# Flamingo decoder block on one core: the queries' stack written by DMA, with a new order of the maxima, and five smaller edits beside it

## Chip, core and metric

The kernel runs on one core of a Trainium2 chip. The metric is the device time in microseconds of one execution. TensorE (PE) multiplies matrices into PSUM, VectorE (DVE) and ScalarE (ACT) do elementwise work and evacuate PSUM, GpSimd (POOL) works on SBUF alone, and SyncE (SP) issues the DMAs here, one after the other in its own program order.

## What is computed

Four layers, each a gated cross-attention and a gated feed-forward, on x of shape (2, 256, 256) with a context of (2, 512, 256):

```python
x = x + tanh(g_xattn[1]) * L1_xattn(layernorm(x), ctx, ctx)   # 16 heads of 16, causal
x = x + tanh(g_ffn[1])   * L1_ffn(layernorm(x), ...)          # routed experts
x = x + tanh(g_xattn[2]) * L2_xattn(layernorm(x), ctx, ctx)   # linear attention
x = x + tanh(g_ffn[2])   * L2_ffn(layernorm(x), ...)          # self attention of 16 heads, then experts
x = x + tanh(g_xattn[3]) * L3_xattn(layernorm(x), ctx, ctx)   # 16 query heads on 4 key heads
x = x + tanh(g_ffn[3])   * L3_ffn(layernorm(x), ...)          # experts

scores = einsum('bhqd,bhkd->bhqk', qh, kh) / sqrt(16)         # L1_xattn and L3_xattn
out = einsum('bhqk,bhkd->bhqd', softmax(scores), vh)
```

In L3 every linear layer is quantised: with gamma the largest magnitude of the whole output y, it gives clip(y * 127 / (gamma + 1e-5)).

## The kernel before, in words

The stages run one after the other (make_plan), each with its own instruction stream on PE, ACT, DVE, POOL and SP; semaphores order them. The change touches six places.

**small_head_attention** (line 1129) is called for L1 (tiles named l1x, causal) and L3 (l3x, not causal). For accuracy each query and key is split into three bf16 parts (split_parts, lines 1081 to 1084, four DVE operations for each half k of the features, so 8 of the 16 heads), and the parts are stacked along the contraction: q_stack has for each head 6 strips of 16 rows (Q_PARTS), 96 rows in all, and three further rows for the negated row maxima. k_stack holds the keys in the same way and was filled by DMAs in an earlier stage (stack_keys, line 1124: one DMA moves one strip of 16 partitions).

The queries' stack is made on PE and ACT: for each head three matmuls with a 0/1 matrix stack_sel pick the rows of the three parts (stack, line 1216) and ACT copies the 96 x 512 result to q_stack (line 1323). Beside that run the plain scores (plain_scores, line 1232), 128 queries by up to 512 keys of one head, whose row maxima DVE takes (maxima, line 1355). In the causal call each has a mask matmul (line 1236) and half of them are 384 wide. For the first batch entry two heads go in one step (16 steps in four PSUM banks); the 32 steps of the second entry use banks 6 and 7. When all 16 steps of the first entry are done, split_maxima cuts the negated maxima in three bf16 parts, turn_maxima (line 1244) transposes them on PE, keep_maxima (line 1327) copies them on ACT, and SP sends them with three DMAs (line 1197) to the last three rows of q_stack. Eight plain steps of the second entry run meanwhile.

Then come 32 units (b, g, kt): turned_scores (line 1261) computes the transposed scores of 4 heads against 128 keys, with the maxima subtracted by the three extra rows; ACT takes the exponential (line 1338); mix (line 1279) multiplies by the values; after four units DVE copies the result to outT (line 1385). The remaining 24 plain steps lie in the first 8 units, three in each. At the end turn-out transposes of all four token tiles (line 1312) are followed by the division on DVE (line 1389).

**ffn_stage** (line 792): POOL computes the remainders of the first two weight tiles (cut, line 978), after the norm's root (line 280) and, in L3 alone, after the root of the router (line 710). **l2_self_attention** (line 1662): POOL does the same for its first weights (line 1855). Both may run while DVE writes the normalised h (lines 311, 314). **L3Context** (line 2011) puts its values in PSUM bank 7. **l3_output** (line 2206): DVE takes the largest magnitude of each partition (line 2250), POOL reduces over the partitions with partition_all_reduce (line 2238), and DVE scales (lines 2252 to 2256).

```python
for h in range(3):
    stack(h)
for n in range(PAIRS):
    plain_scores(n)
    if n + 3 < H:
        stack(n + 3)
pe.wait_ge(q_kept.sem, q_kept.at(H))
turn_maxima(0)
for n in range(PAIRS, PAIRS + FIRST):
    plain_scores(n)
turned_scores(0)
```

Of the kernel before, what the change touches and what calls it, by code (L numbers as in the profile page):

```python
# [19 lines left out]
ALU = mybir.AluOpType  # L20
# [9 lines left out]
P = 128  # L30
# [761 lines left out]
def ffn_stage(nc, c, d, name, norm, residual=None, beside=None, context=None):  # L792
# [11 lines left out]
    with ExitStack() as ctx:  # L804
# [170 lines left out]
        def _(pool):  # L975
# [153 lines left out]
def small_head_attention(nc, c, name, qT, values, kv_heads, causal, finish, norm=None, beside=None, after=None):  # L1129
# [5 lines left out]
    KTILES = CTX // P  # L1135
    ps = c.ps
    with ExitStack() as ctx:
# [9 lines left out]
        m_rest, m_parts = sb("m_rest", [P, TT, H]), sb("m_parts", [P, TT, 3, H], BF16)  # L1147
        m_turned = sb("m_turned", [3 * H, T], BF16)
        probsT = sb("probsT", [P, 3, 4 * S])
        outT, inv = sb("outT", [P, G, T]), sb("inv", [P, TT, H])  # L1150
        m_bf = ps[:, 6, :].bitcast(BF16)


        PAIRS, FIRST = H, 8
        STEPS = PAIRS + 2 * H
        EACH = 3
        LAST = (2 * H - FIRST) // EACH
        between = {n: range(PAIRS + FIRST + EACH * n, PAIRS + FIRST + EACH * (n + 1)) for n in range(LAST)}

        def plain_step(n):  # L1160

            if n < PAIRS:
                return 0, n % 2, 2 * (n // 2), 2, 2 * (n % 2)
            return 1, (n - PAIRS) // H, (n - PAIRS) % H, 1, 6 + n % 2
        q_split, head_stacked, q_kept = sem("q_split", KT), sem("head_stacked", H), sem("q_kept", H)
        scored, maxed = sem("scored", STEPS), sem("maxed", STEPS)
        m_split, m_transposed, m_kept = sem("m_split", B), sem("m_transposed", B), sem("m_kept", B)
        m_stacked = [sem("m_stacked0", 48), sem("m_stacked1", 48)]
        units = [(b, g, kt) for b in range(B) for g in range(G) for kt in range(KTILES)]
        scoredT, exped, mixed = sem("scoredT", len(units)), sem("exped", len(units)), sem("mixed", len(units))  # L1170
        kept, turned = sem("kept", B * G), sem("turned", TT)
# [6 lines left out]
        if norm is not None:  # L1178
            @block.gpsimd
            def _(pool):  # L1180
                norm.gpsimd(pool)
                if beside is not None:
                    beside.fill(pool)
                    pool.wait_ge(q_split.sem, q_split.at(KT))
                    beside.bias_l2_values(pool)

        def span(kt):
            return (P, P) if causal and kt == KTILES - 1 else (0, S)

        @block.sync  # L1190
# [13 lines left out]
        def _(pe):  # L1204
# [6 lines left out]
            def stack(h):  # L1211
                pe.wait_ge(q_split.sem, q_split.at(h // 8 + 1))
                if h >= 2:
                    pe.wait_ge(q_kept.sem, q_kept.at(h - 1))
# [3 lines left out]
                last.then_inc(head_stacked.sem, 1)  # L1218

            def plain_scores(n):  # L1220
                b, half, h0, heads, bank = plain_step(n)
                if n < PAIRS:
                    pe.wait_ge(q_kept.sem, q_kept.at(h0 + heads))
                if n >= PAIRS:
                    pe.wait_ge(m_kept.sem, m_kept.at(1))
                if n >= 2 and n - PAIRS not in (0, 1):
                    pe.wait_ge(maxed.sem, maxed.at(n - 1))
                width = 3 * P if causal and half == 0 else CTX
                q0 = b * S + half * P
                for i in range(heads):  # L1230
                    h = h0 + i
                    last = nc.tensor.matmul(ps[:, bank + i, 0:width], q_stack[0:STACK, h, q0:q0 + P],  # L1232
                                            k_stack[0:STACK, h * kv_heads // H, b * CTX:b * CTX + width],
                                            start=True, stop=not causal)
                    if causal:
                        last = nc.tensor.matmul(ps[:, bank + i, width - P:width], c.ident_bf[:], c.mask_q[:],  # L1236
                                                start=False, stop=True)
                last.then_inc(scored.sem, 1)

            def turn_maxima(b):  # L1240
                pe.wait_ge(m_split.sem, m_split.at(b + 1))
                pe.wait_ge(maxed.sem, maxed.at((PAIRS, STEPS)[b]))
                for t in (2 * b, 2 * b + 1):
                    last = nc.tensor.transpose(m_bf[0:3 * H, (t % 2) * P:(t % 2 + 1) * P],
                                               m_parts[:, t].rearrange("p a h -> p (a h)"), c.ident_bf[:])
                last.then_inc(m_transposed.sem, 1)

            def turned_scores(n):
                b, g, kt = units[n]
                if n < 2:  # L1250
                    pe.wait_ge(maxed.sem, maxed.at(PAIRS))
                else:
# [18 lines left out]
            def mix(n):  # L1271
                b, g, kt = units[n]
                pe.wait_ge(exped.sem, exped.at(n + 1))
                if kt == 0 and n >= 2 * KTILES:
# [10 lines left out]
            for h in range(3):  # L1285
                stack(h)
            for n in range(PAIRS):
                plain_scores(n)
                if n + 3 < H:
                    stack(n + 3)  # L1290
            pe.wait_ge(q_kept.sem, q_kept.at(H))
            turn_maxima(0)
            for n in range(PAIRS, PAIRS + FIRST):
                plain_scores(n)
            turned_scores(0)
            for n in range(len(units)):
                plain = between.get(n, ())
                if n + 1 < len(units):
                    turned_scores(n + 1)
                for p in plain[0:1]:  # L1300
                    plain_scores(p)
                mix(n)
                for p in plain[1:]:
                    plain_scores(p)
                if n == LAST:
                    turn_maxima(1)
                if beside is not None and n == 3 * LAST - 4:
                    beside.sum_means(pe)
            for t in range(TT):
                pe.wait_ge(kept.sem, kept.at(len(units) // KTILES))  # L1310
                for g in range(G):
                    last = nc.tensor.transpose(ps[:, t, g * P:(g + 1) * P], outT[:, g, t * P:(t + 1) * P], c.ident[:])
                last.then_inc(turned.sem, 1)
# [1146 lines left out]
```

## Time and profile before

| | us |
|---|---|
| median of three runs | 929.46 (927.97 to 929.95) |
| the profiled execution | 930.0 |
| its span, first to last instruction | 928.2 |
| PE busy | 783.2 (84%) |
| DVE, ACT, POOL busy | 542.2, 292.9, 241.3 |
| mean granted TensorE clock | 0.92 of full speed |

All intervals below are of the profiled execution; what lies outside the span is 1.8 us. Busy shares are averages over stages with different limits, so the chain of waits is read first, and in it the two calls of small_head_attention, which lie at about 151 to 247 us and 704 to 809 us. A line of the chain has the start, the length and what ran. SPq rows are DMA issues: start, length of the instruction on SP, line, destination and source.

### The profile page before, as it was taken

The numbers are of one execution on the slowest core, as the hardware profiler recorded it, in microseconds if no ns is written. First come the engines' busy times: TensorE is split into PE (matmuls) and PEld (weight loads), VectorE is DVE, ScalarE is ACT, GpSimd is POOL, SyncE is SP. The second block draws the span as 40 slices with busy tenths as digits, with TensorE's granted clock in tenths as the row PEclk, the third lists the DMA queues.
The fourth block names the chain that finished last, engine by engine and source line by source line (L and its number), as shares of the span: only waits on it lengthen the run. The fifth ranks groups of instructions, "written<-read, shape, count | busy, mean of one in ns | idle before, by whom it ended". The sixth has DMA issues, their size and how long they took to land.

```text
span 928.2 us, 13128 instructions
## 1 busy us (share of the span) xinstructions
PE 783.2 (84%) x4554; PEld 583.9 (63%) x4583; DVE 542.2 (58%) x1158; ACT 292.9 (32%) x499; POOL 241.3 (26%) x142
## 2 busy tenths in 40 slices
PE   6898795899889999369999994899996779737997
PEld 3666685444578866258888883788884323325886
DVE  5677875873465561545656656555555875256555
ACT  1233230436533202133434322233320336513331
POOL 3504350100144225032223301245530000013451
PEclk9999998979989999779999998799997779956999
DMA  9601355000222002331111002132220000002210
GB/s 321 166 4 48 65 83 72 1 2 3 91 84 85 23 1 52 106 132 46 46 46 45 11 1 70 43 93 85 85 79 6 0 2 2 1 23 68 85 51 23
DMA packets 23115, 52.24 MB, mean 56 GB/s; under 512 B 3235, under 2 KB 7715, under 8 KB 23075
## 3 DMA queue, kind: packets, MB, share of 16 engines
q1 hardware_dynamic: 23075, 51.71, 20.2%
q8 instruction: 25, 0.41, 0.2%
q14 instruction: 15, 0.12, 0.0%
HBM read 49.01 MB, written 2.49 MB: 55 GB/s over the span
## 4 chain that ended last, share of the span: by engine, by line
PE 72%; DVE 19%; issue 3%; ACT 3%; POOL 2%; DMA 0%; DVEq 0%; ACTq 0%; POOLq 0%
PE ps L893 20%; PE ps L902 10%; PE ps L1279 3%; PE ps L1261 3%; PE ps L1818 3%; PE ps L1232 3%; PE ps L1781 3%; DVE l3x_top L1355 2%; PE ps L1807 2%; PE ps L1734 2%; PE ps L1216 2%; PE ps L1736 2%; PE ps L1735 2%; PE ps L352 2%; PE ps L1519 2%
## 5 line engine op out<-in xcount | busy, mean ns | idle before, releaser
L978 POOL TENSOR_TENSOR l2f_w_rest<-slots,l2f_w_top 128x768 fp32r<-128x768 f32 x25 | 52.5, 2104 | 65.7 <-ACT l2f_w_top L934 51.2
L1855 POOL TENSOR_TENSOR l2a_w_rest<-l2a_w,l2a_w_top 128x1536 fp32r<-128x1536 f32 (+1 forms) x16 | 38.0, 2375 | 116.5 <-ACT l2a_w_top L1882 115.8
L352 PE MATMUL ps<-ident,h 128*128 128x128 f32 x80 | 17.6, 386 | 58.2 <-DVE h L314 36.7
L352 PEld LDWEIGHTS ps<-ident,h 128*128 128x128 f32 x80 | 13.6, 203 | 61.2 <-DVE h L314 29.3
L893 PE MATMUL ps<-h_top,l2f_w_top 128*128 128x512 f32 x100 | 44.9, 449 | 0.0
L978 POOL TENSOR_TENSOR l0f_w_rest<-slots,l0f_w_top 128x768 fp32r<-128x768 f32 x16 | 32.1, 2016 | 47.7 <-ACT l0f_w_top L934 47.7
L1355 DVE TENSOR_REDUCE l3x_top<-ps 128x1 f32<-128x512 f32 (+1 forms) x48 | 39.1, 864 | 9.0 <-PE ps L1232 8.8
L978 POOL TENSOR_TENSOR l3f_w_rest<-slots,l3f_w_top 128x768 fp32r<-128x768 f32 x16 | 32.9, 2063 | 35.8 <-ACT l3f_w_top L934 32.1
L1023 DVE TENSOR_TENSOR l2f_acted<-l2f_acted,ps 128x512 f32<-128x512 f32 x25 | 17.2, 688 | 42.5 <-PE ps L893 42.5
L1355 DVE TENSOR_REDUCE l1x_top<-ps 128x1 f32<-128x384 f32 (+3 forms) x48 | 35.7, 776 | 10.7 <-PE ps L1236 10.4
L1967 DVE COPY l_kT<-ps 128x384 f32<-128x384 f32 x32 | 16.4, 553 | 42.3 <-PE ps L1793 42.3
L893 PE MATMUL ps<-h_rest,l2f_w_top 128*128 128x512 f32 x100 | 40.4, 404 | 0.0
L893 PE MATMUL ps<-h_top,l2f_w_rest 128*128 128x512 f32 x100 | 39.9, 399 | 0.0
L934 ACT CAST l2f_w_top<-slots 128x768 fp32r<-128x768 f32 x25 | 20.7, 835 | 59.9 <-PE ps L902 50.5
L1338 ACT ACTIVATE l3x_probsT<-ps 128x1024 f32<-128x1024 f32 x32 | 32.7, 1024 | 19.0 <-PE ps L1261 16.5
L978 POOL TENSOR_TENSOR l1f_w_rest<-slots,l1f_w_top 128x768 fp32r<-128x768 f32 x14 | 29.0, 2081 | 26.4 <-ACT l1f_w_top L934 26.4
L1338 ACT ACTIVATE l1x_probsT<-ps 128x1024 f32<-128x1024 f32 (+1 forms) x32 | 28.8, 916 | 22.3 <-PE ps L1261 12.4
L1902 ACT ACTIVATE l_kT<-ps,l2a_bias 128x128 f32<-128x128 f32 x64 | 26.1, 420 | 26.1 <-DVE l2a_bias L1950 26.1
L902 PE MATMUL ps<-l2f_w_top,l2f_hid_top 128*128 128x256 f32 x100 | 28.9, 289 | 3.1 <-DVE l2f_hid_rest L1033 3.1
L893 PE MATMUL ps<-h_top,l3f_w_top 128*128 128x512 f32 x64 | 29.4, 459 | 0.3 <-POOL l3f_w_rest L978 0.3
L1781 PE MATMUL ps<-l2a_kT,l2a_qT 128*128 128x256 f32 (+1 forms) x128 | 29.0, 348 | 0.0
L902 PE MATMUL ps<-l2f_w_rest,l2f_hid_top 128*128 128x256 f32 x100 | 28.7, 287 | 0.0
(478 smaller groups left out, 2355.6 us busy)
## 6 DMA issues: line engine op xcount, KB each, us to landing
slots<-in_moe_w SPq DMA_DIRECT2D x55, 384.0 KB, 3.1
l2a_w<-in_l2a_w SPq DMA_DIRECT2D x8, 768.0 KB, 4.4
k_stack<-in_fp_w SPq DMA_DIRECT2D x8, 384.0 KB, 12.0
k_stack<-l0x_k_bounce SPq DMA_DIRECT2D x12, 256.0 KB
l2a_w<-in_l2a_w SPq DMA_DIRECT2D x8, 256.0 KB, 3.1
z<-in_fp_s SPq DMA_DIRECT2D x4, 384.0 KB
k_stack<-in_fp_s SPq DMA_DIRECT2D x4, 384.0 KB
l0x_k_bounce<-l0x_k_parts SPq DMA_DIRECT2D x3, 512.0 KB, 4.1
```

Of the source, the lines that this page charges most:

```text
L352: last = self.nc.tensor.transpose(self.c.ps[:, k, t * P:(t + 1) * P], piece, self.c.ident[:])
L893: last = nc.tensor.matmul(ps[:, 2 * parity + part, :], a[:, slot, at:at + P], b[:, k, :], start=k == 0 and b is h_top and a is w_top, stop ...
L902: last = nc.tensor.matmul(ps[:, 4 + t // 2, (t % 2) * D:(t % 2 + 1) * D], a[:, slot % 2, t * P:(t + 1) * P], b[:, slot, 4 * P:4 * P + D], ...
L978: nc.gpsimd.tensor_tensor(w_rest[:, slot, :], slots[:, slot, :], w_top[:, slot, :], ALU.subtract)\
L1232: last = nc.tensor.matmul(ps[:, bank + i, 0:width], q_stack[0:STACK, h, q0:q0 + P], k_stack[0:STACK, h * kv_heads // H, b * CTX:b * CTX + ...
L1261: last = nc.tensor.matmul(ps[:, bank, at:at + nq], k_stack[0:STACK_M, h * kv_heads // H, b * CTX + kt * P:b * CTX + (kt + 1) * P], q_stack ...
L1279: last = nc.tensor.matmul(ps[32 * r:32 * r + 32, 4 + g % 2, q0:q0 + nq], values[:, b * KTILES + kt, h * kv_heads // H, :], probsT[:, n % 3 ...
L1338: nc.scalar.activation(probs, scores, ACT.Exp, scale=HD ** -0.5).then_inc(exped.sem, 1)
L1355: V.tensor_reduce(top[:, 2 * b + half, h0:h0 + heads], ps[:, bank:bank + heads, 0:width], AX.X, ALU.max)\
L1781: nc.tensor.matmul(to, qT[:, q0:q0 + P], kT[:, b * S:b * S + (half + 1) * P], start=True, stop=False)
L1818: last = nc.tensor.matmul(ps[:, ACC + t // 2, (t % 2) * D:(t % 2 + 1) * D], a[:, t * P:(t + 1) * P], b[:, phase // 2 % 2, at:at + D], star ...
L1855: nc.gpsimd.tensor_tensor(w_rest[:, slot, lo:hi], w[:, slot, lo:hi], w_top[:, slot, lo:hi], ALU.subtract).then_inc(cut.sem, 2)
```

## The change

In small_head_attention the selection matmuls and ACT's copies go. SP writes q_stack: for each half k of the features 6 strips times 8 heads, 48 DMAs of 16 partitions x 512 bf16, 96 in all. The split of half 1 moves from DVE to POOL. The plain scores are single steps of one head in banks 6 and 7, ordered by groups of four heads: 16 steps (groups 0 and 1 of the first batch entry, all from half 0) ahead of the units, then two in each of 24 units. Maxima are split, transposed, copied and sent (three DMAs) for each group, eight times. The transposes and divisions of the first two token tiles move between the units 28 and 29. Beside that: POOL's first cuts wait for the normalised h, and in the ffn the router's root goes behind them; L3Context's values go to bank 3; l3_output reduces over the partitions with a transpose and a matmul on PE and a DVE reduction between them.

```diff
@@ ffn_stage, POOL
                 norm.gpsimd(pool)
-                router.gpsimd(pool)
+                pool.wait_ge(norm.normed.sem, norm.normed.at(TT))
                 for j in range(2):
                     cut(j, j)
+                router.gpsimd(pool)
@@ small_head_attention
-        PAIRS, FIRST = H, 8
-        STEPS = PAIRS + 2 * H
-        EACH = 3
+        STEPS = 8 * GROUPS
+        AHEAD = 16
+        PLAIN_UNITS = (STEPS - AHEAD) // 2
+        def plain_step(p):
+            return p // 32, p % 2, 4 * (p // 8 % G) + p % 8 // 2, 6 + p % 2
...
+            pool.wait_ge(q_split.sem, q_split.at(1))
+            split_parts(pool, nc.gpsimd, c.pool_own, qT[:, 1, :], [q_parts[:, i, 1, :] for i in range(3)],
+                        rest[:, 1, :]).then_inc(q_split.sem, 1)
...
         @block.sync
         def _(sp):
             if beside is not None:
                 beside.load(sp)
-            for b in range(B):
-                sp.wait_ge(m_kept.sem, m_kept.at(b + 1))
+            for k in range(KT):
+                sp.wait_ge(q_split.sem, q_split.at(k + 1))
+                for row, part in enumerate(Q_PARTS):
+                    for head in range(8):
+                        sp.dma_start(q_stack[row * HD:(row + 1) * HD, 8 * k + head, :],
+                                     q_parts[head * HD:(head + 1) * HD, part, k, :]).then_inc(q_stacked[k].sem, 16)
+            for i in range(GROUPS):
+                b, g = i // G, i % G
+                sp.wait_ge(m_kept.sem, m_kept.at(i + 1))
                 for part in range(3):
-                    sp.dma_start(q_stack[STACK + part:STACK + part + 1, :, b * S:(b + 1) * S],
-                                 m_turned[part * H:(part + 1) * H, b * S:(b + 1) * S]).then_inc(m_stacked[b].sem, 16)
+                    sp.dma_start(q_stack[STACK + part:STACK + part + 1, 4 * g:4 * g + 4, b * S:(b + 1) * S],
+                                 m_turned[4 * part:4 * part + 4, i % 2, :]).then_inc(m_stacked[i % 2].sem, 16)
...
-            def stack(h):
...
-                for part in range(3):
-                    last = nc.tensor.matmul(ps[0:STACK, 4 + h % 2, :], c.stack_sel[:, h % 8, part, :],
-                                            q_parts[:, part, h // 8, :], start=part == 0, stop=part == 2)
+            def plain_scores(p):
+                b, half, h, bank = plain_step(p)
+                if p in (0, AHEAD):
+                    pe.wait_ge(q_stacked[h // 8].sem, q_stacked[h // 8].at(768))
+                if p >= 2:
+                    pe.wait_ge(maxed.sem, maxed.at(p - 1))
...
             def turned_scores(n):
-                if n % 16 == 0:
-                    pe.wait_ge(m_stacked[b].sem, m_stacked[b].at(48))
+                if kt == 0:
+                    pe.wait_ge(m_stacked[i % 2].sem, m_stacked[i % 2].at(48 * (i // 2 + 1)))
...
+            for p in range(AHEAD):
+                plain_scores(p)
+                if p == 10:
+                    turn_maxima(0)
             turned_scores(0)
             for n in range(len(units)):
                 if n + 1 < len(units):
                     turned_scores(n + 1)
+                if n < PLAIN_UNITS:
+                    plain_scores(AHEAD + 2 * n)
                 mix(n)
+                if n < PLAIN_UNITS:
+                    plain_scores(AHEAD + 2 * n + 1)
+                if n % KTILES == 0 and n // KTILES + 1 < GROUPS:
+                    turn_maxima(n // KTILES + 1)
...
+                if n in (PLAIN_UNITS + 4, PLAIN_UNITS + 5):
+                    pe.wait_ge(maxed.sem, maxed.at(STEPS))
+                    if beside is not None:
+                        pe.wait_ge(beside.mean_ready.sem, beside.mean_ready.at(4))
+                    turn_out(n - PLAIN_UNITS - 4)
+            for t in (2, 3):
+                turn_out(t)
@@ small_head_attention, ACT
-            for h in range(H):
-                act.wait_ge(head_stacked.sem, head_stacked.at(h + 1))
-                nc.scalar.copy(q_stack[0:STACK, h, :], ps[0:STACK, 4 + h % 2, :]).then_inc(q_kept.sem, 1)
...
+                if n % KTILES == 2 and n // KTILES + 1 < GROUPS:
+                    keep_maxima(n // KTILES + 1)
@@ l2_self_attention, POOL
             norms[1].gpsimd(pool, root_only=True)
+            pool.wait_ge(norms[1].normed.sem, norms[1].normed.at(TT))
             rest(0, 0, 0, QKV, qkv_top, qkv_cut)
@@ L3Context
-                last = T_.matmul(ps[:, 7, t * 64:(t + 1) * 64], c.ctxT[:, k, t * P:(t + 1) * P],
+                last = T_.matmul(ps[:, 3, t * 64:(t + 1) * 64], c.ctxT[:, k, t * P:(t + 1) * P],
@@ l3_output
+            pe.wait_ge(reduced.sem, reduced.at(1))
+            nc.tensor.transpose(ps[0:1, 5, 0:P], largest[:], c.ident[:]).then_inc(row_turned.sem, 1)
+            pe.wait_ge(row_reduced.sem, row_reduced.at(1))
+            nc.tensor.matmul(all_largest, c.l3_small["ones"][0:1, :], row_largest[:], start=True, stop=True)\
+                .then_inc(spread.sem, 1)
...
-            pool.wait_ge(reduced.sem, reduced.at(1))
-            nc.gpsimd.partition_all_reduce(all_largest[:, 0:1], largest[:, 0:1], P, bass.bass_isa.ReduceOp.max)\
-                .then_inc(all_reduced.sem, 1)
...
+            dve.wait_ge(row_turned.sem, row_turned.at(1))
+            V.tensor_reduce(row_largest[:], ps[0:1, 5, 0:P], AX.X, ALU.max).then_inc(row_reduced.sem, 1)
+            dve.wait_ge(spread.sem, spread.at(1))
```

## Rows read from the trace of the kernel before

**Rows 1.** The page: the span, and the chain's shares by engine.

```profile
span 928.2 us, 13128 instructions
...
PE 72%; DVE 19%; issue 3%; ACT 3%; POOL 2%; DMA 0%; DVEq 0%; ACTq 0%; POOLq 0%
```

**Rows 2.** The chain in the L1 attention: start, length, what ran.

```profile
161.22 0.70 DVE l1x_q_parts L1084
...
191.34 1.71 PE ps L1261 x8
...
216.05 1.03 ACT l1x_probsT L1338
...
230.78 1.03 ACT l1x_probsT L1338
...
241.29 1.97 PE ps L1312 x16
```

**Rows 3.** The chain in the L3 attention.

```profile
725.41 0.70 DVE l3x_q_parts L1084
...
757.00 1.71 PE ps L1261 x8
...
765.11 0.68 PE ps L1232 x2
...
778.74 0.54 PE ps L1261 x4
...
802.86 0.56 PE ps L1261 x4
...
805.23 0.44 DVE l3x_outT L1385
...
808.56 0.44 DVE z L2271
```

**Rows 4.** PE's groups, L1 attention: operation, count, busy us, mean ns, idle before.

```profile
L1216 PE MATMUL ps<-l1x_q_parts,stack_sel 128*96 128x512 bf16 x48 | 14.0, 413 | 3.3 <-DVE l1x_q_parts L1084 3.3
```

**Rows 5.** SP's DMA issues in order of time: start, length, line, count.

```profile
107.41 2.82 SPq L1124 DMA_DIRECT2D k_stack<-l0x_k_bounce  x6
...
215.06 1.77 SPq L1197 DMA_DIRECT2D l1x_q_stack<-l1x_m_turned  x3
...
568.95 0.34 SPq L852 DMA_DIRECT2D l2f_sel<-in_sel  x1
```

**Rows 6.** The view of tile l1x_q_stack: time from issue to landing.

```profile
DMA to landing us min/median/max: 1.8/1.9/1.9
```

**Rows 7.** The view of tile l1x_top: the maxima, ns shortest, median, longest.

```profile
L1355 DVE TENSOR_REDUCE l1x_top<-ps x48: 548/691/1226, 166.2 to 211.0; 128x1 f32<-128x384 f32 x16, 128x1 f32<-128x512 f32 x16, 128x2 f32<-128x768 f32 x8, 128x2 f32<-128x1024 f32 x8
```

**Rows 8.** ACT in order of time: the copy of the maxima.

```profile
185.86 0.37 ACT L1327 COPY l1x_m_turned<-ps 48x256 bf16<-48x256 bf16 x1 [4.72 <-PE ps L1244]
```

**Rows 9.** DVE's normalised rows: line 311 in two stages, line 314 undisturbed.

```profile
L311 DVE TENSOR_SCALAR h<-z,l2a_norm_rstd x4: 341/342/3501, 394.3 to 398.2; 128x256 f32<-128x256 f32 x4
L311 DVE TENSOR_SCALAR h<-z,l2f_norm_rstd x4: 342/1113/1892, 572.5 to 576.4; 128x256 f32<-128x256 f32 x4
...
389.70 1.38 DVE L314 TENSOR_SCALAR z<-x,l2z_norm_moments,l2z_norm_rstd 128x256 f32<-128x256 f32 x4 [1.16 <-POOL l2z_norm_rstd L280]
```

**Rows 10.** POOL in order of time, start of the L2 experts.

```profile
572.45 3.61 POOL L978 TENSOR_TENSOR l2f_w_rest<-slots,l2f_w_top 128x768 fp32r<-128x768 f32 x2
```

**Rows 11.** The chain from L3's output into its experts.

```profile
822.42 1.23 DVE l3o_largest L2250
...
824.34 0.17 DVE l3o_scale L2252
...
830.17 1.64 issue
...
840.95 1.79 POOL l3f_w_rest L978
```

**Rows 12.** PE's view of line 2064: a matmul with four columns.

```profile
L2064 PE MATMUL ps<-l_sums,l_ones x2: 253/263/273, 227.4 to 227.5; 128*128 128x4 f32 x2
```

More of the change, by code:

```diff
@@ L1135, in small_head_attention @@
     KTILES = CTX // P
+    GROUPS = B * G
     ps = c.ps
@@ L1228, in plain_scores @@
                 width = 3 * P if causal and half == 0 else CTX
                 q0 = b * S + half * P
[L1230 to L1237, printed above, removed]
@@ L1238, in plain_scores @@
-                last.then_inc(scored.sem, 1)
[L1240 to L1245, printed above, removed]
+                last = nc.tensor.matmul(ps[:, bank, 0:width], q_stack[0:STACK, h, q0:q0 + P],
+                                        k_stack[0:STACK, h * kv_heads // H, b * CTX:b * CTX + width],
+                                        start=True, stop=not causal)
@@ new lines, in plain_scores, with turn_maxima @@
+                if causal:
+                    last = nc.tensor.matmul(ps[:, bank, width - P:width], c.ident_bf[:], c.mask_q[:],
+                                            start=False, stop=True)
+                last.then_inc(scored.sem, 1)
+            def turn_maxima(i):
+                pe.wait_ge(m_split.sem, m_split.at(i + 1))
+                if i >= 2:
+                    pe.wait_ge(kept.sem, kept.at(i - 1))
+                for half in range(2):
+                    last = nc.tensor.transpose(m_bf(i)[:, half * P:(half + 1) * P],
+                                               m_parts[:, i % 2, half].rearrange("p a h -> p (a h)"), c.ident_bf[:])
@@ L1283, in mix, with turn_out @@
                 last.then_inc(mixed.sem, 1)
[L1285 to L1294, printed above, removed]
+            def turn_out(t):
+                pe.wait_ge(kept.sem, kept.at(G * (t // 2 + 1)))
+                for g in range(G):
+                    last = nc.tensor.transpose(ps[:, out_bank(t), g * P:(g + 1) * P], outT[:, g, t * P:(t + 1) * P],
+                                               c.ident[:])
+                last.then_inc(turned.sem, 1)
@@ L1347, in _, with maxima @@
                 norm.ready(dve)
-            for k in range(KT):
-                split_parts(dve, V, own, qT[:, k, :], [q_parts[:, i, k, :] for i in range(3)], rest[:, k, :])\
-                    .then_inc(q_split.sem, 1)
-            def maxima(n):
-                b, half, h0, heads, bank = plain_step(n)
+            split_parts(dve, V, own, qT[:, 0, :], [q_parts[:, i, 0, :] for i in range(3)], rest[:, 0, :])\
+                .then_inc(q_split.sem, 1)
+            def maxima(p):
+                b, half, h, bank = plain_step(p)
@@ new lines, in place @@
+            def place(t):
+                dve.wait_ge(turned.sem, turned.at(t + 1))
+                heads = ps[:, out_bank(t), :].rearrange("p (h e) -> p h e", h=H)
+                settle(dve, own, V.reciprocal(inv[:, t, :], heads[:, :, HD]))
+                finish(dve, own, t, heads[:, :, 0:HD], inv[:, t, :].unsqueeze(2).broadcast_to([P, H, HD]))
+            for p in range(AHEAD):
+                maxima(p)
+                if p % 8 == 7:
+                    split_maxima(p // 8)
+            for n, (b, g, kt) in enumerate(units):
+                if n < PLAIN_UNITS:
+                    maxima(AHEAD + 2 * n)
+                    maxima(AHEAD + 2 * n + 1)
+                    if kt == KTILES - 1:
+                        split_maxima(n // KTILES + 2)
+                if beside is not None and n == PLAIN_UNITS:
@@ L1380, in _ @@
                     beside.sums_of_weights(dve)
-                if beside is not None and n == 3 * LAST - 2:
+                if beside is not None and n == PLAIN_UNITS + 2:
                     beside.means(dve)
+                if n in (PLAIN_UNITS + 4, PLAIN_UNITS + 5):
+                    place(n - PLAIN_UNITS - 4)
                 if kt == KTILES - 1:
```

142 lines of the change are left out of this document (52 added, 90 removed).

## The prediction

> **What bounds the kernel now.** The first view is the page's chain of waits: 72% of the span is PE's, 19% DVE's, and DMA has no share [rows 1]. So a DMA is hidden today, and one that comes onto the chain is a new cost. The next view is that chain inside the two attentions. In L1 the first half of the queries is split at 161.92 (161.22 + 0.70), the transposed scores start at 191.34 and the last mix is copied at 241.29 [rows 2]. The 29.4 us ahead of the transposed scores are PE's: selection matmuls, 48 with 14.0 us busy [rows 4], plain scores and their maxima. In L3 the same points are 726.11, 757.00 and 805.67 [rows 3]. The reader is to see that nothing there waits for SP. The third view is SP's issues in order of time: how long one DMA holds SP's queue [rows 5].
>
> **The queries' stack.** Removed per attention are 48 selection matmuls and 16 copies; added are 96 DMAs on SP. PE's first plain score waits for the first 48, and the transposed scores wait for the maxima of group 0, whose three DMAs stand on the same queue behind all 96. So the start of the transposed scores is fixed by SP: split + 96p + what the three DMAs take, with p the time from one issue to the next. Two rows give p. Six strips of 16 partitions into k_stack took 2.82 us: (2.82 + 0.04) / 6 = 0.477, taking 0.04 for the gap. Three DMAs from SBUF to SBUF took 1.77 us, 0.60 each [rows 5]. The new DMA has the first one's shape (16 partitions, plain runs) and the second one's ends. I take 0.50, nearer to the first, which is the longer series of the same strips, and keep both as bounds; below both, a lone issue took 0.34 [rows 5], so 0.37 with a gap is the least I read anywhere. The landing of 1.9 us [rows 6] comes once, since three DMAs issued 0.6 us apart each landed in 1.8 to 1.9: landings overlap.
>
> With p = 0.50 the first 48 end at 185.9, land at 187.8, and the 16 plain steps at some 0.7 us (a maximum is 0.55 or 0.69 [rows 7]) end near 200. SP is busy to 209.9; the three DMAs of group 0 go out 0.6 us apart and the last lands 1.2 + 1.9 = 3.1 us later, at 213.0. That is 21.7 us after 191.34. In L3: 726.11 + 48 + 3.1 = 777.2, 20.2 us after 757.00. Sum: **+41.9 us** (192p - 54.1). POOL's split of half 1 hides behind SP's first 48 DMAs; if SP were faster than some 0.15 us it would show. Nothing else is queued behind SP at that time.
>
> **The units.** From there to the end of the mixes L1 takes 49.95 us today. Of that, plain-free units cost (230.78 - 216.05) / 12 = 1.23 us each [rows 2]. In L3, 22 such starts lie from 778.74 to 802.86, so 24.12 / 21 = 1.15 each, and a plain step adds 0.68 / 2 = 0.34 on PE [rows 3]; for L1's, half of them narrower but with a mask, I take 0.30. After the change all 48 remaining steps lie in the units, where 24 lie now: L1 32 x 1.23 + 48 x 0.30 = 53.8, L3 36.8 + 16.3 = 53.1 against 48.7 today. Eight transposes of maxima add some 0.3 each (a small matmul took 0.26 [rows 12]), 2.4. So +6.2 and +6.8. DVE has two maxima of 0.55 to 0.69 in a unit of 1.8 to 1.9 us and does not bind. Each group's maxima pass ACT's copy (0.37 [rows 8]) and three DMAs (3.1): 3.5 us between transpose and use. Three units cover that where they hold plain scores; the last group has shorter units, so I add 2 us per attention (bounds 0 and 8, a stall of about 1 us at each group). Below, the units could gain back all of it if the PE time seen in the chain is partly waiting: 0. **+17 us** together.
>
> **The end of the attention.** Two tiles are divided inside the units. In L3 two of four divisions, each 0.65 us of the stretch 806.40 to 809.0 which ends in [rows 3], leave the path, and PE takes a microsecond of transposes into the units: -0.3. In L1 PE's matmuls for L3's context follow the transposes, and all 16 stay on PE: 0. The other bank costs nothing: its last reader is done by then.
>
> **POOL's cuts behind the normalised h.** Four operations of line 311 need 4 x 0.342 = 1.38, as line 314's four did, but one took 3.50 in the self attention and one 1.89 with a second slow one in the experts [rows 9], while POOL's first cuts ran from 572.45 [rows 10]. The stretches were 4.3 and 4.2 us, so 2.9 us each are lost. After the change h comes 2.9 us earlier and the cuts start 1.4 us later, ahead of PE's first use in both stages. In the self attention I take -2.9. In the experts the cuts now lie beside DVE's evacuation: between 0 and one blocked operation given back, I take -2.4; in L1 the first cut starts after h already, 0.
> The Trainium skill (SBUF — State Buffer, Who interferes with whom) says that a DVE operation with two SBUF inputs is blocked for the whole of a GpSimd operation that reads SBUF. The 3.50 of [rows 9] agrees in kind. By that rule up to one of the two cuts in 3.61 us, 1.8, would come back in each of the L2 and L3 expert stages, 983 becoming 985.
>
> **L3's output.** From the end of the reduction (823.65) to DVE's next operation 0.69 us pass [rows 11]; instead come two small PE operations (0.26 each by the nearest row [rows 12]), a DVE reduction of 128 columns (about 0.3) and four handovers of about 0.15: 1.4, so +0.7. But POOL's next root started 1.64 us late with nothing to wait for [rows 11]; without the reduction on POOL I take that away. PE's first matmul then waits for its router scores rather than for the cut that ends at 842.74. Together -0.6 (bounds -1.6 and +1.5). All cuts and the output: **-5.9 us**.
>
> **The sum.** 41.9 + 17 - 0.3 - 5.9 = +52.7 us. The profiled execution took 930.0, 0.5 above the median; 930.0 + 52.7 = **983 us**, and the median would be judged against 929.5. A measurement of this kernel can tell about 0.2% from no change.
>
> **The rivals.** *Faster, by cheap issues.* The whole sum is 192p - 43.3, zero at p = 0.226. If so many small DMAs in a row leave SP faster than that, the stack is hidden, and PE is spared 14 us of selection per attention [rows 4]. At p = 0.1 the first 48 land 6.7 us after the split, and the 16 plain steps with two splits of maxima, some 13 us, bind: the transposed scores start at 181.6 and 745.8, 9.7 and 11.2 us sooner. With +17, -0.3 and -5.9 that gives 920, with the units' term at 0 903. For it: a strip is only 16 KB. Against: even the lone issue of 0.34 [rows 5] is half as long again as the 0.226 at which it turns. Chance 0.04.
> *Less slow, by the shortest issue.* At p = 0.37 the sum is +27.7, with the units at 0 +11: 941 to 958. Against: only issues after a long wait were that short. Chance 0.07.
> *Much slower, DMAs one after the other.* If each had to land before the next starts, p is 1.9 and the sum +321: 1251. Against: the overlapped landings [rows 6]. Chance 0.03.
> The Trainium skill (DMA: Bandwidth & Descriptors, Anatomy of one DMA) fits about 2.0 us plus the bytes to one DMA, there from GpSimd's queue. By that rule without overlap the time would be this rival's; [rows 6] agrees with the 2 us of one, not with adding them up.
> *That the order alone sets the time*, as a stall at every group: the bound of 8 us per attention, 995; it lies in the main case.
>
> **How the numbers follow.** The main case, p between 0.477 and 0.60, has 0.85. With p = 0.477 and the units at 0 it gives 961; with 0.60 and 8 us more in the units 1010. The range 957 to 1010 takes that in and the edge of the short issue. Faster 0.04, same 0.01, slower 0.95.
>
> **What would show it.** SP's issues: 96 into q_stack in a row, 0.48 to 0.60 apart. The first plain score about 26 us after the split of half 0, the first transposed scores about 51 us after it, PE idle ahead of both, with DMA or SP's queue named as releaser. Units of 1.8 to 1.9 us with plain scores. Line 311's operations at 0.34. No late root after L3's output. Issues under 0.23 us, or transposed scores at 195 in L1, would make the forecast wrong in sign.

## The result, and the profile after

The changed kernel takes 1013.3 us (median of 4 runs, 1010.3 to 1015.7) against 928.7: a ratio of 1.091, 95% interval 1.087 to 1.0945. The profiled execution took 1010.3 us, 80.3 more than the profiled one of before. Slower was forecast, but by 52.7 us, and the end of the range, 1010, is 3 us below the median.

The page of the changed kernel: span, chain by engine, chain by line.

```profile
span 1008.5 us, 13218 instructions
...
PE 36%; DVE 7%; SPq 7%; issue 5%; DMA 1%; POOL 1%; ACT 1%; DVEq 0%; POOLq 0%; ACTq 0%
PE ps L893 12%; PE ps L902 6%; SPq L1204 6%; PE ps L1828 2%; PE ps L1791 2%; PE ps L1817 2%; PE ps L1744 2%; PE ps L1746 2%; PE ps L1745 2%; DMA l3x_q_stack<-l3x_m_turned 1%; PE ps L352 1%; PE ps L880 1%; PE ps L1261 1%; DVE l2a_mix_top L1984 1%; DVE l2a_mix_rest L1986 1%
```

This chain can be followed back only to 435 us, so it holds L3's attention and not L1's, and its shares can't be set beside those of [rows 1] one by one. It has one new entry: SP's queue, 7% of the span, and in it L1204, the queries' DMAs, with 6%. SP in order of time, start and length, L1 and then L3:

```profile
162.83 61.22 SPq L1204 DMA_DIRECT2D l1x_q_stack<-l1x_q_parts  x96
224.09 53.28 SPq L1210 DMA_DIRECT2D l1x_q_stack<-l1x_m_turned  x24
...
761.96 61.97 SPq L1204 DMA_DIRECT2D l3x_q_stack<-l3x_q_parts  x96
823.97 55.60 SPq L1210 DMA_DIRECT2D l3x_q_stack<-l3x_m_turned  x24
```

61.22 / 96 = 0.638 us from one issue to the next, the one number that matters most here. The view of tile l1x_q_stack (ns shortest, median, longest; first and last start; the last line is PE's idle time in us until these DMAs had landed) and, from the same view of l3x_q_stack, the transposed scores of L3:

```profile
L1261 PE MATMUL ps<-l1x_q_stack,k_stack x128: 219/272/421, 227.1 to 283.5; 99*128 99x256 bf16 x96, 99*128 99x128 bf16 x32
L1204 SPq DMA_DIRECT2D l1x_q_stack<-l1x_q_parts x96: 512/589/807, 162.8 to 223.5; - x96
...
L1232 PE MATMUL ps<-k_stack,l1x_q_stack x64: 326/389/634, 195.1 to 272.4; 96*128 96x384 bf16 x32, 96*128 96x512 bf16 x32
...
  DMA l1x_q_stack<-l1x_q_parts: 35.4, 1
```

```profile
L1261 PE MATMUL ps<-l3x_q_stack,k_stack x128: 269/272/421, 827.0 to 885.4; 99*128 99x256 bf16 x128
```

The first half of the queries is split at 162.8 in L1 and 761.9 in L3. Plain scores start 32.3 and 31.8 us later, transposed scores 64.3 and 65.1 us later, where the chain of [rows 2, 3] gives 29.4 and 30.9. PE sat idle 35.4 us until the DMAs had landed. What it did meanwhile is seen in the windows of the changed kernel, from the split to the first plain score, to the first transposed one, and to the last copy (length, then busy time of PE, PEld, DVE, ACT, POOL with the number of operations, the granted clock, DMA's share and GB/s):

```profile
162.80:195.10 32.30, 0.00 (x0) 0.01 (x1) 0.00 (x0) 0.00 (x0) 7.63 (x5) 0.50 0.09 25
195.10:227.10 32.00, 9.79 (x35) 2.66 (x36) 10.77 (x24) 1.65 (x2) 0.00 (x0) 0.50 0.09 25
227.10:285.40 58.30, 53.83 (x568) 28.39 (x568) 40.22 (x95) 33.57 (x43) 0.00 (x0) 0.96 0.02 4
```

All engines but POOL are idle for 32 us. PE's granted clock is 0.50 (1.2 GHz) until the transposed scores start and 0.96 on average behind that, so 2.4 GHz nearly throughout. Outside the attentions, four lines of DVE's and POOL's order around L3's output, and the views of lines 339 and 311:

```profile
903.48 1.22 DVE L2264 TENSOR_REDUCE l3o_largest<-l3o_y 128x1 f32<-128x1024 f32 x1
...
906.12 0.16 DVE L2268 TENSOR_SCALAR l3o_scale<-ps 128x1 f32<-128x1 f32 x1 [0.68 <-PE ps L2248]
...
911.77 0.17 DVE L307 TENSOR_SCALAR l3f_norm_var<-l3f_norm_moments 128x4 f32<-128x4 f32 x1
...
912.02 1.01 POOL L280 TENSOR_TENSOR l3f_norm_rstd<-l3f_norm_var,minus_half 128x4 f32<-128x4 f32 x1 [12.94 <-DVE l3f_norm_var L307]
```

```profile
L339 DVE TENSOR_TENSOR h_rest<-hT,h_top x3: 1114/1475/1774, 296.9 to 916.9; 128x512 fp32r<-128x512 f32 x3
...
L311 DVE TENSOR_SCALAR h<-z,l2a_norm_rstd x4: 345/346/354, 435.0 to 435.8; 128x256 f32<-128x256 f32 x4
L311 DVE TENSOR_SCALAR h<-z,l2f_norm_rstd x4: 345/345/354, 609.3 to 610.1; 128x256 f32<-128x256 f32 x4
```

The end reduction takes 906.12 - 904.70 = 1.42 us in place of 0.69, the root follows its variance at once, and line 311 is no longer held up as in [rows 9].

Where the 80.3 us came from, by the same points in both traces: 0.9 lies ahead of the first edit; then

| term | forecast | measured | of it |
|---|---|---|---|
| stack, both attentions | +41.9 | +69.1 | 34.9 in L1, 34.2 in L3 |
| units | +17 | +20.7 | 8.4 in L1, 12.3 in L3 |
| end of the attentions | -0.3 | -3.1 | 1.9 in L1, 1.2 in L3 |
| POOL's cuts, L3's output | -5.9 | -7.3 | 6.5 between the attentions, 0.8 behind L3's |

For before, the starts of the transposed scores are those of the chain's rows; the instructions themselves begin 0.2 us earlier, at 191.13 and 756.80, which would move 0.4 us from the units to the stack.

### The profile page after: what moved, and what is told of

Its sections match the earlier page's. It is cut to its first block, busy times and chain, and to the rows that moved or that the text cites. A ratio compares the mean times of both kernels' runs of the same rounds, so it can differ in the third digit from the quotient of the medians.

```text
span 1008.5 us, 13218 instructions
## 1 busy us (share of the span) xinstructions
PE 766.0 (76%) x4514; PEld 573.2 (57%) x4514; DVE 546.9 (54%) x1231; ACT 279.9 (28%) x479; POOL 248.0 (25%) x149
## 4 chain that ended last, share of the span: by engine, by line
PE 36%; DVE 7%; SPq 7%; issue 5%; DMA 1%; POOL 1%; ACT 1%; DVEq 0%; POOLq 0%; ACTq 0%
PE ps L893 12%; PE ps L902 6%; SPq L1204 6%; PE ps L1828 2%; PE ps L1791 2%; PE ps L1817 2%; PE ps L1744 2%; PE ps L1746 2%; PE ps L1745 2%; DMA l3x_q_stack<-l3x_m_turned 1%; PE ps L352 1%; PE ps L880 1%; PE ps L1261 1%; DVE l2a_mix_top L1984 1%; DVE l2a_mix_rest L1986 1%
## 5 line engine op out<-in xcount | busy, mean ns | idle before, releaser
L1358 DVE TENSOR_REDUCE l3x_top<-ps 128x1 f32<-128x512 f32 x64 | 42.9, 689 | 64.1 <-PE ps L1232 63.4
L1358 DVE TENSOR_REDUCE l1x_top<-ps 128x1 f32<-128x384 f32 x64 | 38.8, 622 | 65.1 <-PE ps L1236 65.0
L978 POOL TENSOR_TENSOR l2f_w_rest<-slots,l2f_w_top 128x768 fp32r<-128x768 f32 x25 | 52.7, 2110 | 64.6 <-ACT l2f_w_top L934 52.4
L1232 PE MATMUL ps<-k_stack,l3x_q_stack 96*128 96x512 bf16 x64 | 29.1, 459 | 41.1 <-DMA l3x_q_stack<-l3x_q_parts 39.0
L1232 PE MATMUL ps<-k_stack,l1x_q_stack 96*128 96x384 bf16 x64 | 26.1, 416 | 37.9 <-DMA l1x_q_stack<-l1x_q_parts 35.4
L352 PE MATMUL ps<-ident,h 128*128 128x128 f32 x80 | 17.0, 382 | 48.0 <-DVE h L314 32.3
L1232 PEld LDWEIGHTS ps<-k_stack,l3x_q_stack 96*128 96x128 bf16 x64 | 6.4, 101 | 60.2 <-issue 42.5
L1024 DVE TENSOR_TENSOR l2f_acted<-l2f_acted,ps 128x512 f32<-128x512 f32 x25 | 17.2, 687 | 41.9 <-PE ps L893 41.9
L1261 PE MATMUL ps<-l3x_q_stack,k_stack 99*128 99x256 bf16 x128 | 20.9, 290 | 23.7 <-DMA l3x_q_stack<-l3x_m_turned 23.7
L934 ACT CAST l2f_w_top<-slots 128x768 fp32r<-128x768 f32 x25 | 20.7, 835 | 60.2 <-PE ps L902 50.8
L1232 PEld LDWEIGHTS ps<-k_stack,l1x_q_stack 96*128 96x128 bf16 x64 | 6.4, 101 | 53.7 <-issue 38.6
L1261 PE MATMUL ps<-l1x_q_stack,k_stack 99*128 99x256 bf16 (+1 forms) x128 | 21.2, 269 | 20.3 <-DMA l1x_q_stack<-l1x_m_turned 20.3
```

Of the source, the lines that this page charges most:

```text
L352: last = self.nc.tensor.transpose(self.c.ps[:, k, t * P:(t + 1) * P], piece, self.c.ident[:])
L934: nc.scalar.copy(w_top[:, slot, :], slots[:, slot, :]).then_inc(top_ready.sem, 1)
L978: nc.gpsimd.tensor_tensor(w_rest[:, slot, :], slots[:, slot, :], w_top[:, slot, :], ALU.subtract)\
L1232: last = nc.tensor.matmul(ps[:, bank, 0:width], q_stack[0:STACK, h, q0:q0 + P], k_stack[0:STACK, h * kv_heads // H, b * CTX:b * CTX + widt ...
L1261: last = nc.tensor.matmul(ps[:, bank, at:at + nq], k_stack[0:STACK_M, h * kv_heads // H, b * CTX + kt * P:b * CTX + (kt + 1) * P], q_stack ...
L1358: V.tensor_reduce(top[:, 2 * b + half, h:h + 1], ps[:, bank, 0:width], AX.X, ALU.max)\
```

## The experiments

The edits are shown shortened: semaphores and unchanged arguments are left out.

**What one issue costs.** 84 DMAs in seven forms stand behind the end of the kernel before, 12 of each:

```
+ for i in range(12): sp.dma_start(k[16:32, 1+i, 0:512], k[0:16, 0, 0:512])
+ for i in range(12): sp.dma_start(probe[i], k[0:16, 0, 0:512])
+ for i in range(12): sp.dma_start(k[16:32, 1+i, 0:512], probe[i])
...
+ for i in range(12): act.dma_start(k[32:48, 1+i, 0:512], k[0:16, 0, 0:512])
```

> The kernel before with 84 DMAs behind its end, 12 each of seven forms; their time at the end is not of interest, the duration of one issue is. Forms on SyncE's queue: 16 rows of 1 KB from on-chip memory to on-chip memory; the same to DRAM; the same from DRAM; 16 rows of 64 bytes on-chip to on-chip; 96 rows of 1 KB on-chip to on-chip; 1 row of 1 KB; and, beside the last, 16 rows of 1 KB on-chip to on-chip on ScalarE's queue. Theory (two on-chip ends make the issue longer, bytes and rows do not): 0.59 us on-chip to on-chip for all of 16, 1 and 16 short rows, about 0.43 us where one end is DRAM. Rival (rows set it): 1 row far below 0.5 us, 96 rows far above 0.6 us. Rival (a queue that is full sets it): the first of 12 about 0.43 us and the later ones longer. On ScalarE about the same as on SyncE.

The views of the seven lines: 16 rows of 1 KB on-chip to on-chip, to DRAM, from DRAM, then on-chip to on-chip 16 rows of 64 bytes, 96 rows of 1 KB, 1 row of 1 KB, and the first form on ScalarE's queue.

```profile
L2366 SPq DMA_DIRECT2D k_stack<-k_stack x12: 551/589/591, 925.3 to 932.2; - x12
L2369 SPq DMA_DIRECT2D probe_rows<-k_stack x12: 354/420/422, 934.0 to 939.0; - x12
L2372 SPq DMA_DIRECT2D k_stack<-probe_rows x12: 303/420/422, 940.6 to 945.5; - x12
L2375 SPq DMA_DIRECT2D k_stack<-k_stack x12: 507/589/590, 947.2 to 954.4; - x12
L2378 SPq DMA_DIRECT2D k_stack<-k_stack x12: 533/595/597, 956.1 to 963.0; - x12
L2381 SPq DMA_DIRECT2D k_stack<-k_stack x12: 512/589/605, 965.1 to 972.0; - x12
L2388 ACTq DMA_DIRECT2D k_stack<-k_stack x12: 597/611/777, 965.1 to 972.3; - x12
```

On SP the medians fall into two groups, 0.59 to 0.60 with both ends on-chip and 0.42 with one end in DRAM; from 1 to 96 rows and from 1 KB to 96 KB on-chip hardly anything changes (0.589 to 0.595). So the rivals by rows and by a full queue fall. The shortest of a group is below its median, and the issues stand some 0.04 apart: (932.2 - 925.3) / 11 = 0.63 is the price in a long series. The kernel before showed it already. This is its view of line 1197, the maxima's DMAs, which also have both ends on-chip:

```profile
L1197 SPq DMA_DIRECT2D l1x_q_stack<-l1x_m_turned x6: 502/589/640, 186.2 to 216.2; - x6
```

The strips of line 1124 in [rows 5] come from DRAM (l0x_k_bounce); their median in that trace is 0.43.

**The same 96 from DRAM.** The parts go to DRAM first (3 stores a half) and are read back by one head and part at a time.

```
+ sp.dma_start(bounce[part, k], q_parts[:, part, k, :])
- q_parts[head * HD:(head + 1) * HD, part, k, :]
+ bounce[part, k, head * HD:(head + 1) * HD]
```

> As the run with 18 DMAs, but the reading back is by one head and part at a time: 96 DMAs per attention from DRAM into the stack, plus 6 stores. Theory (the price of an issue is set by its two ends, 0.63 us a piece between on-chip ends and 0.45 where one end is DRAM, as in the probe): 96 x 0.45 + 2 x 3.5 for the stores = 50 us, transposed scores 53 us after the split in place of 64.3 and 65.1, total about 988 us; the group of DMAs has a median of 0.42 us. Rival (in this place an issue costs 0.59 whatever its ends): about 1017 us.

The view of l1x_q_stack in this run:

```profile
L1266 PE MATMUL ps<-l1x_q_stack,k_stack x128: 219/272/421, 217.8 to 274.1; 99*128 99x256 bf16 x96, 99*128 99x128 bf16 x32
L1209 SPq DMA_DIRECT2D l1x_q_stack<-l1x_q_bounce x96: 302/420/472, 167.4 to 214.3; - x96
```

993.7 us (one run). The split ends at 164.6, so the transposed scores come 53.2 us after it (54.4 in L3), as expected; 0.42 is the price of the ends in place too. The total is 6 above what I expected.

**Two queues.** ScalarE, idle there, issues the odd heads' 48:

```
+ def stack_heads(eng, first): ... for head in range(first, 8, 2): eng.dma_start(...)
+ stack_heads(sp, 0)
+ stack_heads(act, 1) 
```

> The changed kernel with the same 96 DMAs of each attention split between two queues: SyncE issues the even heads' 48, ScalarE (idle there) the odd heads' 48. Nothing else changes. Theory (the issue of one queue is the limit: 96 x 0.638 = 61.3 us): each queue needs 48 x 0.638 = 30.6 us, the maxima's DMAs follow, and the first transposed scores start about 34 us after the split of the queries' first half in place of 64.3 and 65.1 us; total about 950 us (1010 less 2 x 30). Rival (the transfers themselves, or the paths that the queues share, are the limit): the 96 still take 61 us, total about 1010 us. Rival (the group order is what is late): the stack is ready at 31 us but the transposed scores do not start before 50 us, total above 980 us.

```profile
L1264 PE MATMUL ps<-l1x_q_stack,k_stack x128: 219/272/421, 196.9 to 254.4; 99*128 99x256 bf16 x96, 99*128 99x128 bf16 x32
...
L1201 SPq DMA_DIRECT2D l1x_q_stack<-l1x_q_parts x48: 524/597/821, 162.5 to 193.2; - x48
L1201 ACTq DMA_DIRECT2D l1x_q_stack<-l1x_q_parts x48: 600/611/857, 162.5 to 192.9; - x48
```

954.4 us, ratio 1.027 [1.025, 1.029]. The same view shows both queues issuing side by side, each at nearly the price that one has alone, and the transposed scores 34.5 us after the split (35.5 in L3). 59 us are gone with the same DMAs and bytes: the serial issue on one queue was the cost, neither the transfers nor the order.

**Eighteen DMAs.** As the run from DRAM, but all eight heads in one reading DMA, 3 stores and 6 loads a half.

```
+ sp.dma_start(q_stack[row * HD:(row + 1) * HD, 8 * k:8 * k + 8, :],
+              bounce[part, k].rearrange("(h d) n -> d h n", d=HD))
```

> The changed kernel with the queries' stack still written by DMA, but by 18 DMAs per attention in place of 96: the three parts of each half are stored to DRAM and read back six times, all eight heads in one DMA. Theory (the number of issues is the cost, not that DMAs write the stack): a half takes 3 issues at 0.45, about 2 us of landing, 6 issues at 0.45 to 0.5 and about 3 us of landing, some 9 us; the first plain scores start 9 to 10 us after the split in place of 32, the first transposed scores 21 to 23 us after it in place of 64.3 and 65.1 (the run with selection matmuls and the group order: 20.0 and 20.7); total about 1010 less 2 x 42 = 926 us, 922 to 932. Rival (GpSimd's split of the second half, late by its 7 us wait in the third layer, becomes the limit): the third layer's stack ends over 25 us after the split and the total is 940 us.

```profile
L1265 PE MATMUL ps<-l1x_q_stack,k_stack x128: 219/272/421, 186.4 to 243.6; 99*128 99x256 bf16 x96, 99*128 99x128 bf16 x32
```

930.7 us, ratio 1.0014 [1.0002, 1.0027]. The split ends at 163.3 in L1, and the transposed scores start 23.1 us after it (22.8 in L3). So a stack written by DMA is not slow in itself: with the whole rest of the change kept, 78 fewer issues per attention take back 82.6 us. POOL's late split of the second half in L3 (last section) held SP until 732.91 but did not make the transposed scores later than in L1.

**The order alone.** The changed kernel with stack and split as before: selection matmuls, ScalarE's copies.

```
- sp.dma_start(q_stack[row * HD:(row + 1) * HD, 8 * k + head, :], ...)
+ stack(h)      # 3 selection matmuls a head, into banks 0 and 1
+ nc.scalar.copy(q_stack[0:STACK, h, :], ps[0:STACK, h % 2, :])
```

> The changed kernel with the queries' stack written as before (48 selection matmuls on TensorE and 16 copies on ScalarE per attention, split of both halves on VectorE), and the new order by groups of four heads, the new order of GpSimd's work and the new end reduction kept. Theory (two causes that add: 34.9 and 34.2 us of late stack, and units that take 8.4 and 12.3 us longer in the group order): transposed scores start about 27 to 30 us after the split as before (29.4 and 30.9), units stay 8 and 12 us longer, total about 941 us (1010 less 69), 935 to 950. Rival (the group order costs only because the stack is late and engines and clock stand cold behind it): units go back to 50 us, total about 920 to 924 us. Rival (the group order gains by starting the transposed scores earlier): below 920 us.

924.95 us, ratio 0.9956 [0.9936, 0.9976]. My sum was 16 us too high, but not as the first rival has it: the units stay long. The windows of this run, and then of the kernel before, each from the split to the transposed scores and on to the last copy, in L1 and in L3:

```profile
162.40:182.40 20.00, 16.70 (x82) 8.62 (x83) 13.29 (x29) 10.85 (x18) 4.17 (x1) 0.91 0.00 1
182.40:241.80 59.40, 54.90 (x568) 28.84 (x568) 40.16 (x95) 33.57 (x43) 0.00 (x0) 0.94 0.01 4
720.30:741.00 20.70, 17.39 (x67) 8.29 (x68) 14.27 (x29) 10.85 (x18) 0.00 (x0) 0.83 0.00 1
741.00:802.10 61.10, 54.37 (x454) 22.31 (x454) 40.34 (x84) 35.20 (x39) 0.00 (x0) 0.93 0.01 2
sum 161.20, PE 143.36 PEld 68.07 DVE 108.07 ACT 90.47 POOL 4.17; mean PE 35.84 PEld 17.02 DVE 27.02 ACT 22.62 POOL 1.04
```

```profile
161.90:191.30 29.40, 24.87 (x131) 12.46 (x132) 23.17 (x32) 10.96 (x18) 4.18 (x1) 0.85 0.01 1
191.30:241.30 50.00, 46.62 (x502) 22.89 (x499) 21.38 (x47) 30.48 (x37) 0.00 (x0) 0.96 0.02 4
...
sum 159.00, PE 143.25 PEld 63.77 DVE 90.38 ACT 85.21 POOL 4.18; mean PE 35.81 PEld 15.94 DVE 22.60 ACT 21.30 POOL 1.04
```

In L1 the units are 9.4 us longer and the stretch ahead of them 9.4 us shorter; PE's busy time over all four windows is 143.4 us, against 143.3 before. The group order moves plain scores from ahead of the units into them. PE is the busiest engine on both sides, and the exchange costs 2.2 us in 159. In the changed kernel only its loss remained, since the start was SP's.

**The small edits alone.** The kernel before with POOL's waits ahead of its cuts and the new end reduction; the attention is that of before.

```
+ pool.wait_ge(norm.normed.sem, norm.normed.at(TT))
- nc.gpsimd.partition_all_reduce(all_largest[:, 0:1], ...)
+ nc.tensor.transpose(ps[0:1, 5, 0:P], largest[:], c.ident[:])
```

> The kernel before with only the three edits outside the small-head attentions: GpSimd's cuts of the first expert weights wait for the norm (feed-forwards of the second layer and the others of that form, and the second layer's attention), and the end reduction of the third layer's output by TensorE in place of GpSimd. Theory (they are independent of the attentions): about 6 us faster, 923 us: norm of the second layer's attention 3 to 5 us shorter, norm of its feed-forward 2 to 3 us shorter, third layer's output about 1 us shorter, up to 1.8 us given back where GpSimd's cuts now stand beside VectorE's subtractions. Rival (the waits only move the cuts, and the first expert tile is late instead): 929 us, no change.

922.0 us, ratio 0.9945 [0.9925, 0.9965], so 3 to 7 us faster. Line 311 takes its 0.35 us per operation in both stages, as in the changed kernel. How much is each edit's was not run apart.

**A stack in two ways.** With the group order the first transposed scores need only heads 0 to 7. These come from selection matmuls, heads 8 to 15 from 9 DMAs through DRAM, hidden behind them. The edit is shown against the run of the order alone.

```
- for h in range(H): act.wait_ge(head_stacked...); nc.scalar.copy(...)
+ for h in range(8): act.wait_ge(head_stacked...); nc.scalar.copy(...)
+ sp.dma_start(q_stack[row * HD:(row + 1) * HD, 8:16, :], bounce[part].rearrange("(h d) n -> d h n", d=HD))
```

> The group order and the small edits with the stack divided: heads 0 to 7 by selection matmuls and ScalarE's copies as in the kernel before, heads 8 to 15 by 9 DMAs through DRAM (both halves split on VectorE). Theory (with the group order the first transposed scores need only heads 0 to 7, and TensorE works through 48 selection matmuls, 14 us, before them): 24 selection matmuls, 7 us of TensorE, leave each start; transposed scores start 13 to 15 us after the split in place of 20.0 and 20.7, the DMAs are hidden behind it; total about 913 us (925 less 12). Rival (VectorE's 16 maxima and the split set the start): 17 to 18 us, total about 920 us. Rival (the second half lands late and the plain scores from the 17th wait for it): no gain, 925 us.

918.4 us, ratio 0.9865 [0.9845, 0.9886], the fastest kernel here. The transposed scores come 17.2 and 17.4 us after the split. That is the first rival's size, but VectorE alone is not its reason: it was busy 11.8 of these 17.2 us, waited 5.1 us for PE, and PE waited 2.8 us for it. The view of l1x_q_stack shows the last step, the maxima's DMAs from 177.7 and the transposed scores at 180.8, the 3.1 us of the prediction. By the ratios, 0.9865 and 0.9945, this kernel is faster than the small edits alone. The two profiled executions do not show it, as one is the slowest of its five (920.75) and the other the fastest of its nine (919.93). In this pair the L1 experts start 2.1 us earlier (256.4 to 258.5), and L2's attention 0.7 us later (400.3 to 399.6): the gain was given back between them. Two windows over L1's experts, this run above and the small edits alone below:

```profile
256.40:276.40 20.00, 17.51 (x73) 13.94 (x72) 13.80 (x32) 6.85 (x10) 6.70 (x4) 0.79 0.21 63
276.40:322.40 46.00, 46.00 (x258) 39.55 (x258) 25.73 (x42) 13.35 (x20) 19.93 (x10) 1.00 0.17 55
```

```profile
258.50:278.50 20.00, 17.46 (x87) 13.90 (x86) 13.85 (x35) 7.61 (x11) 8.91 (x5) 0.95 0.22 69
278.50:321.80 43.30, 43.30 (x245) 37.30 (x244) 24.77 (x40) 12.60 (x18) 18.14 (x9) 1.00 0.20 58
```

PE is busy 17.5 us of the first 20 in both, but at a mean clock of 0.79 against 0.95 it does 73 matmuls in place of 87, so the stretch takes 66.0 us in place of 63.3. Why the clock stayed at 1.2 GHz longer in this execution is open, and so is whether it does in the others.

**The same division in the old order.** The kernel before with the small edits and heads 8 to 15 by DMA.

> The kernel before with the small edits and heads 8 to 15 of the stack by 9 DMAs through DRAM, heads 0 to 7 by selection matmuls and copies; the order of the scores is that of before. Theory (VectorE's 16 maxima over two heads, 1.23 us each, then set the start): transposed scores 24 to 25 us after the split in place of 29.4 and 30.9; total about 912 us (922 less 10). Rival (VectorE is the limit already): 922 us, no change.

926.05 us, ratio 0.9964 [0.9952, 0.9977]: no gain over the small edits alone (0.9945): the rival's case, VectorE, 4 us dearer than it had it. The window of L1, split to transposed scores, here above and of the small edits alone below:

```profile
163.00:193.50 30.50, 24.06 (x106) 10.52 (x107) 22.95 (x32) 6.30 (x10) 4.17 (x1) 0.67 0.23 40
```

```profile
162.00:191.30 29.30, 24.71 (x131) 12.33 (x132) 23.07 (x32) 10.94 (x18) 4.16 (x1) 0.85 0.01 1
```

DVE is busy 23 us in both, and PE 24.1 against 24.7 with 25 matmuls fewer, at a clock of 0.67 against 0.85. DVE's sixteen maxima over two heads follow one another there with waits of 0.48 us at most, so I read them as the pace: fewer matmuls left PE slower, not the stretch shorter. That the lower clock came from the fewer matmuls is argued, not shown.

## Why the prediction was wrong, step by step

**The step that failed is the stack, in one term of its sum: p.** The mechanism held. PE waits for SP alone; landings overlap and count once (1.8 us at the median); the three DMAs of group 0 stand behind all 96, and 96 x 0.638 + 3.1 = 64.3 us, the measured start in L1 (in L3 one issue took 1.72 us, hence 65.1). But p was 0.638 where I took 0.50. The choice was between a row of the same shape and a row of the same ends, both in [rows 5], and I chose the shape, as the longer series. The probe shows that among its forms shape counts for next to nothing and the ends for 0.17 us; the longer series came from DRAM. Nor was the row of the same ends a bound: 0.60 is the mean of three DMAs of which the first was short, 0.50 against 0.59. The median of one and its gap, 0.589 + 0.049, is the price in a series, and the median stood in the view of the kernel before. With p = 0.638 the stack is 192 x 0.638 - 54.1 = +68.4 and the forecast 930.0 + 68.4 + 17 - 0.3 - 5.9 = 1009.2, against 1010.3. That this comes so close is partly luck, as the other terms were off by +3.7, -2.8 and -1.4 us and largely cancel. The range failed for the same reason: its upper end was built on 0.60 as the largest p. It also took in 8 us more in the units, where its own bound, 8 us per attention against the 2 taken, allows 12.

**The units** were 3.7 us short, inside the bounds, nearly all of it in L3 (12.3 against 8.8; in L1 8.4 against 8.2). Behind the first transposed scores PE waited 0.6 us (L1) and 2.2 us (L3) for maxima's DMAs, where I had added 2 each. It also waited for DVE, six times and 3.1 and 3.4 us in all, ahead of the transposes of the maxima (by the view for DVE's copy of the mix); that wait stands in no term of the sum. In L3 the run of the order alone has the same two waits, 2.3 and 3.4 us, so they come from the order. With the 2 us taken off they make up L3's 3.5 us; in L1, where they make 1.7, another term must have been too large. What I did not see is what the order gains ahead of the units when the stack is in time, 9.4 and 10.2 us; it did not matter here, as SP set the start.

**The end of the attention** gave 3.1 us, not 0.3: in L1 too it is 1.9 us shorter from the last copy to the experts' first matmul, which I had put at 0. There too half of the 16 transposes now lie between the units.

**POOL's cuts and L3's output** came out near -5.9: -7.3 in the profile, and by themselves -5.1 [-7.0, -3.2] from the ratio. The reduction cost the 0.7 forecast, and the late root is gone. The price forecast for cuts beside DVE's evacuation was paid as well: line 339 took 0.68 at the median before, and 1.11 to 1.77 after (the 1.11 is L1's, where a cut lay beside it before, too, and it took 0.70). The Trainium skill (SBUF — State Buffer, Who interferes with whom) says that a DVE operation with two SBUF inputs and a GpSimd operation that reads SBUF contend; the trace agrees, with 1.77 us in L3, where POOL's first two cuts ran from 914.53 for 3.57 us and this operation started at 916.88. It ended at 918.65, 0.55 us behind the cuts; in L2 the distance is 0.55 us as well (614.64 and 614.09), so what it costs depends on how much of the cut is left when it starts. The 3.50 of [rows 9], which the prediction set beside that rule, is not a case of it: line 311 has one tensor as input and a scalar for each row. That the cuts held it up is shown by the small edits alone, where it takes 0.35.

**The rivals** by cheap and by shortest issues fall (0.59 at the median, 0.507 the shortest of 192), and so does one DMA after the other (1.9). Nor does the order set the time, as it takes 924.95 us alone; of the stalls at the groups, bounded by 8 us per attention, the two waits of the units came to 3.7 us in L1 and 5.6 in L3.

## What to carry to other kernels

In the forms tried here a DMA held its queue for the same time whether it moved 1 KB or 96 KB, so count issues before bytes: 96 strips held one queue 61 us, and with the same data in 18 DMAs through DRAM the transposed scores, behind it, already started at 23 us. Price an issue from a row with the same two ends, by the median of one plus its gap in a long series, never by the mean of a short burst. And moving work to the other side of a start gained nothing here while PE was the busiest engine on both sides; it showed only where another limit, SP's queue, stood on one of them.

## What the hardware showed beside that

In a series of plain strips an on-chip to on-chip DMA holds its queue 0.59 us, one with an end in DRAM 0.42, on SP; on ScalarE's queue 0.61 on-chip to on-chip. For such strips the detour through DRAM is therefore also cheaper per issue. The 0.42 is no rule for every DMA with an end in DRAM: in the kernel before line 202's from DRAM (z<-in_fp_s, 384 KB each) took 0.62 at the median and never less than 0.60, and single ones, as of line 852, 0.33 to 0.34. What sets these was not tried.

POOL's first TENSOR_TENSOR behind a partition reduction stood 7 us late, with nothing to wait for; a CAST between them ran at once. The order of POOL in L3's attention in the run with 18 DMAs, where the reduction ended at 717.30:

```profile
722.04 0.61 POOL L1082 CAST l3x_q_parts<-l3x_qT 128x512 bf16<-128x512 f32 x1 [4.74 <-DVE l3x_q_parts L1085]
729.83 1.14 POOL L1083 TENSOR_TENSOR z<-l3x_qT,l3x_q_parts 128x512 f32<-128x512 f32 x1 [7.17 <-issue]
```

The Trainium skill (GPSIMD Engine Reference, Instruction dispatch) states that the first call of a freshly loaded GpSimd kernel pays for loading it, about 6 us. Here the gap was 7.15 us in the changed kernel and 7.17 in this run, and in L1, with no reduction ahead of it, there was none; that it is a load no run here shows. The late root of [rows 11] is of the same kind: it is a TENSOR_TENSOR too, and started 7.50 us after the reduction of L3's output had ended (824.31 to 831.81). The 1.64 us of the chain were only what was left of that when its variance was ready.
